# Moving recurrence steps between slots, and moving statistics and the low half of x to ScalarE and TensorE

### What is the reference?

```python
q = l2norm(silu(causal_conv1d(x @ Wq, cq_w, cq_b)))  / sqrt(d)
k = l2norm(silu(causal_conv1d(x @ Wk, ck_w, ck_b)))
v = silu(causal_conv1d(x @ Wv, cv_w, cv_b))
gate, beta = x @ Wg, sigmoid(x @ Wb)
def step(S, qkvb):                                   # for each token
    err = (v_t - einsum('bhk,bhkv->bhv', k_t, S)) * b_t
    S = S + einsum('bhk,bhv->bhkv', k_t, err)
    return S, einsum('bhk,bhkv->bhv', q_t, S)
attn = (o * rsqrt(mean(o * o) + 1e-5) * nw * silu(gate)) @ Wo
ffn(x) = dequant(mx_quantize(x)) @ dequant(mx_quantize(weight)).T + bias
x = x + layernorm(attn(layernorm(x)))                # x is (8, 2048, 512) float32
out = x + layernorm(ffn(layernorm(x)))
```

### What was edited?

The plan says with "@" where a recurrence step goes: the slots 6 to 9 with the grams have none, and the slots 10, 12, 15 and 17 have two. ScalarE sums x and the squares of its distance from the mean for the groups from the third on, and GpSimd makes mean and scale of them, in place of VectorE's statistics. TensorE subtracts x_hi from the transposed x in the bank (new items r0 and r1), and ScalarE copies the remainder to x_lo, in place of VectorE's subtraction. The first taps of both halves of the keys stand in slot 0 of ScalarE's list, ahead of the copy of u; before, they stood in slots 1 and 2. The residual rows of a group are loaded when the inverse is begun. Besides, GpSimd takes the first half of the rows' scale ahead of the norms of the keys, both squares of o stand in slot 0, and one normalisation of x1 stands ahead of the rest of its slot.

```diff
--- before.py
+++ after.py
...
-        plan = ("k1.0 k1.1 q0.0", "q0.1", "beta",
-                "", "q1.0 q1.1", "v0.0",
+        STEP = "@"
+        plan = ("@ k1.0 k1.1 q0.0", "@ q0.1", "@ beta",
+                "@ q1.0", "@ q1.1", "@ v0.0",
                 "gram0 v0.1", "gram1 v1.0", "gram2 v1.1",
-                "gram3 g0.0", "y0.0", "y0.1",
-                "y1.0", "", "y1.1 d0 d1 g0.1",
-                "f0.0", "f0.1", "f1.0",
-                "x0 x1", "f1.1", "g1.0",
-                "g1.1 k0.0", "k0.1", "")
+                "gram3 g0.0", "@ y0.a @ y0.b", "@ y0.c y0.d",
+                "@ y1.a @ y1.b", "@ y1.c", "@ y1.d d0 d1 g0.1",
+                "@ f0.a @ f0.b", "@ f0.c f0.d", "@ f1.a @ f1.b",
+                "@ x0 x1", "@ f1.c f1.d r0 r1", "@ g1.0",
+                "@ g1.1 k0.0", "@ k0.1", "@")
...
         def in_order(slots):
-            return list(dict.fromkeys(item.split(".")[0] for items in slots for item in items.replace("+", " ").split()))
+            return list(dict.fromkeys(item.split(".")[0] for items in slots for item in items.split() if item != STEP))
         def plan_of(body):
-            return plan if body < groups else last_plan if body == groups else ("",) * (3 * NC)
+            return plan if body < groups else tuple(f"{STEP} {items}" for items in last_plan) if body == groups else ("",) * (3 * NC)
+
+        def steps_in(body, slot):
+
+            counts = [items.split().count(STEP) for items in plan_of(body)]
+            return range(sum(counts[:slot]), sum(counts[:slot + 1]))
...
                    for name in names.split()}
+        bank_no.update({f"r{n}": bank_no[f"x{n}"] for n in range(2)})
...
         for n in range(2):
-            emptied[f"x{n}"] = (xlo_made, -1, n + 1)
+            emptied[f"x{n}"] = emptied[f"r{n}"] = (xlo_made, -1, n + 1)
             emptied[f"d{n}"] = (dt_made, 3, n + 1)
...
             emptied[f"gram{n}"] = (gram_made, 0, 2 * n + 2)
-        stage_of = {"x": "front", "b": "front", "k": "front", "q": "front", "v": "front",
+        stage_of = {"x": "front", "r": "front", "b": "front", "k": "front", "q": "front", "v": "front",
                     "d": "last", "f": "last", "y": "tail", "g": "front"}
...
                     else:
-                        sp.wait_ge(gated.sem, gated.after(g, NT))
+                        sp.wait_ge(inv_begun.sem, inv_begun.after(g + 2, 1))
                 sp.wait_ge(res_loaded.sem, res_loaded.after(back(g, 1), 16))
...
                 for kc in range(Q4):
-                    last = pe.transpose(b[:, P * kc:P * kc + P], x_n[:, n, P * kc:P * kc + P], ident[:])
+                    last = pe.matmul(b[:, P * kc:P * kc + P], x_n[:, n, P * kc:P * kc + P], ident[:], start=(kc == 0), stop=False,
+                                     is_transpose=True, skip_group_check=True)
                 last.then_inc(xt_full.sem, 1)
+
+            def take_high_x(g, n):
+
+                pe.wait_ge(xt_made.sem, xt_made.after(g, n + 1))
+                pe.matmul(bank[bank_no[f"x{n}"]][:].rearrange("p (c t) -> p c t", c=Q4), minus_ident16[:],
+                          x_hi[parity(g)][:, :, P * n:P * n + P], start=False, stop=True, skip_group_check=True)\
+                  .then_inc(rest_of_x.sem, 1)
...
                     return turn_x(back(g0, -1), int(name[1]), open_bank(name, i))
+                if name[0] == "r":
+                    return take_high_x(back(g0, -1), int(name[1]))
                 if name[0] == "d":
...
                     pe.wait_ge(lo_made, len(w_pieces))
-                for c in range(NC):
-                    for n, step in enumerate((read_state, solve, update)):
-                        if "back" in stages:
-                            step(g1, c)
-                        if i == 0:
-                            for name in rests_at.get(3 * c + n, ""):
-                                rest_of(name)
-                        if i == 0 and (c, n) == TURN_MAX_AT:
-                            turn_max()
-                        if i == 0 and (c, n) == SPREAD_AT:
-                            spread_max()
-
-                        for items in plan_of(i)[3 * c + n].split():
-                            if runs(items.split(".")[0], i):
-                                steps = part_of(items, i)
-                                if steps:
-                                    weave(steps)
+                for slot in range(3 * NC):
+                    if i == 0:
+                        for name in rests_at.get(slot, ""):
+                            rest_of(name)
+                    if i == 0 and slot == TURN_MAX_AT:
+                        turn_max()
+                    if i == 0 and slot == SPREAD_AT:
+                        spread_max()
+                    steps = iter(steps_in(i, slot))
+                    for item in plan_of(i)[slot].split():
+                        if item == STEP:
+                            k = next(steps)
+                            if "back" in stages:
+                                (read_state, solve, update)[k % 3](g1, k // 3)
+                        elif runs(item.split(".")[0], i):
+                            products = part_of(item, i)
+                            if products:
+                                weave(products)
...
+
+            def move_low_x(g, n):
+
+                act.wait_ge(rest_of_x.sem, rest_of_x.after(g, n + 1))
+                act.activation(x_lo[parity(g)][:, :, P * n:P * n + P],
+                               bank[bank_no[f"x{n}"]][:].rearrange("p (c t) -> p c t", c=Q4), ACT.Copy).then_inc(xlo_made.sem, 1)
...
+            def sum_x(g):
+                act.wait_ge(x_loaded.sem, x_loaded.after(g, 16))
+                act.wait_ge(x_squared.sem, x_squared.after(back(g, 1), NT))
+                for n in range(NT):
+                    act.activation(x_unused[:, n], x_in[:, n], ACT.Copy, accum_out=x_sum[:, n:n + 1]).then_inc(x_summed.sem, 1)
+
+            def square_x(g):
+                act.wait_ge(x_mean_made.sem, x_mean_made.after(g, 1))
+                for n in range(NT):
+                    act.activation(x_unused[:, n], x_in[:, n], ACT.Square, bias=x_neg[:, n:n + 1], accum_out=x_ssq[:, n:n + 1])\
+                        .then_inc(x_squared.sem, 1)
+
...
                 def front_part(n):
-                    for item, at in enumerate((1, 2, 3, 5, 7, 9)):
+                    for item, at in enumerate((0, -1, 3, 5, 7, 9)):
                         if n == at:
...
                             split_low(name)
+                    if n == 9 and ahead and g0 + 1 >= FIRST_ACT:
+                        sum_x(back(g0, -1))
+                    if n == 10 and ahead and g0 + 1 >= FIRST_ACT:
+                        square_x(back(g0, -1))
                     if n == 14 and ahead:
...
                         move_x(back(g0, -1), 1)
+                    if n == 19 and ahead:
+                        move_low_x(back(g0, -1), 0)
+                        move_low_x(back(g0, -1), 1)
                 def tail_part(n):
-                    if n in (0, 1):
-                        square_o(g2, n)
+                    if n == 0:
+                        for h in range(NT):
+                            square_o(g2, h)
                     if n in (12, 15):
...
                 def last_part(n):
-                    if n in (4, 5):
-                        norm_x1(g3, n - 4)
+                    if n == 4:
+                        norm_x1(g3, 0)
                     if n in (17, 20):
...
-                for c in range(NC):
-                    for n, step in enumerate((move_z, move_u, move_state)):
+                for slot in range(3 * NC):
+                    for k in steps_in(i, slot):
                         if rec:
-                            step(g1, c)
-                        if rec and n == 2:
-                            move_o(g1, c)
-                        if front:
-                            front_part(3 * c + n)
-                        if tail:
-                            tail_part(3 * c + n)
-                        if (end or weight_half) and 3 * c + n in (7, 8):
-                            divide_rows(g3, 3 * c + n - 7)
-                        if (end or weight_half) and 3 * c + n == 14:
-                            move_d(g3, 0)
-                            move_d(g3, 1)
-                        if (i, 3 * c + n) == (1, 20):
-                            sum_outputs()
-                        if (i, 3 * c + n) == (2, 20):
-                            sum_wf()
-                        if (i, 3 * c + n) == (3, 3):
-                            centre_wf()
-                        if end:
-                            last_part(3 * c + n)
+                            (move_z, move_u, move_state)[k % 3](g1, k // 3)
+                        if rec and k % 3 == 2:
+                            move_o(g1, k // 3)
+                    if end and slot == 5:
+                        norm_x1(g3, 1)
+                    if front:
```

(73 more changed lines are left out.)

### What does the profiler show before the change?

How to read it: one execution, slowest core, us unless ns; L and a number is a source line. 1 busy time by engine, 2 the same in 40 slices (tenths; PEclk the granted TensorE clock), 3 DMA queues, 4 the chain that set the end, 5 groups by cost and what they waited for, 6 DMA issues and landing times.

```text
span 623.1 us, 32619 instructions; the slowest of 8 cores (618.3 to 623.1 us)
## 1 busy us (share of the span) xinstructions
PE 544.4 (87%) x14354; PEld 377.7 (61%) x14354; DVE 508.8 (82%) x1247; ACT 320.7 (51%) x922; POOL 285.8 (46%) x411
## 2 busy tenths in 40 slices
PE   1998999778798988999899989998899989879995
PEld 0883677556656764577656765587557765544431
DVE  1399789998998889887989899879989799965552
ACT  2858538544745484436743484337643673323331
POOL 4016021719872457436472456345662644274241
PEclk9998999989997998999999998999999999979997
DMA  5800100200011001100110001110100010011001
GB/s 173 271 3 1 35 2 6 72 3 4 3 38 37 5 5 36 37 24 18 38 37 20 21 7 35 37 37 5 37 3 21 21 38 4 20 55 37 20 36 50
DMA packets 10323, 21.04 MB, mean 34 GB/s; under 512 B 963, under 2 KB 963, under 8 KB 10182
## 3 DMA queue, kind: packets, MB, share of 16 engines
q1 hardware_dynamic: 10182, 18.95, 9.4%
HBM read 14.75 MB, written 4.19 MB: 30 GB/s over the span
## 4 chain that ended last, share of the span: by engine, by line
PE 53%; DVE 19%; issue 12%; ACT 9%; POOL 4%; DMA 1%; POOLq 0%; SPq 0%; ACTq 0%; DVEq 0%
PE bank L664 6%; PE o_ps L615 6%; PE bank L548 6%; DVE acc L1132 6%; PE bank L549 5%; PE bank L550 5%; PE bank L684 5%; PE bank L539 5%; PE bank L605 4%; DVE outer L1219 4%; DVE inv L1223 4%; ACT grid_q L931 3%; PE state_ps L615 2%; PE chain_ps L615 2%; ACT acc L819 2%
## 5 line engine op out<-in xcount | busy, mean ns | idle before, releaser
L1132 DVE SCALAR_TENSOR_TENSOR acc<-bank,taps,acc 128x253 f32<-128x253 f32 (+2 forms) x252 | 104.0, 469 | 0.0
L1223 DVE TENSOR_TENSOR inv<-inv,outer 128x30 f32<-128x30 f32 (+14 forms) x240 | 86.8, 362 | 8.0
L1219 DVE TENSOR_TENSOR outer<-inv 128x30 f32<-128x30 f32 (+14 forms) x240 | 87.3, 364 | 6.8
L854 ACT ACTIVATE u_sb<-o_ps 128x128 f32<-128x128 f32 x64 | 17.9, 280 | 104.4 <-PE o_ps L615 104.3
L664 PE MATMUL bank<-w_o,o_gated 128*128 128x512 f32 x128 | 67.1, 642 | 1.5 <-issue 1.4
L684 PE MATMUL bank<-w_f,late_rows 128*128 128x512 f32 x128 | 64.8, 631 | 0.0
L1574 POOL TENSOR_TENSOR o_rstd<-o_var,minus_half 128x16 f32<-128x16 f32 x16 | 46.5, 2918 | 20.2 <-DVE o_var L1245 20.2
L1560 POOL TENSOR_TENSOR neg_b_gram<-neg_b_gram,mask_rows 128x256 f32<-128x256 f32 x32 | 22.7, 727 | 59.9 <-DVE neg_b_gram L1180 59.9
L1546 POOL TENSOR_TENSOR kv_tok<-v_tok,k_norm 128x1024 f32<-128x1024 f32 x8 | 15.3, 1912 | 73.5 <-issue 73.5
L931 ACT ACTIVATE grid_q<-z_q,inv_scale 128x32 fp8e4<-128x32 f32 x224 | 48.9, 311 | 0.0
L605 PE MATMUL bank<-kq 32*32 32x64 f32 x2048 | 37.6, 217 | 11.8 <-issue 11.1
(11 more groups left out here) (248 smaller groups left out, 1496.7 us busy)
## 6 DMA issues: line engine op xcount, KB each, us to landing
x_in<-in_x_dram SPq DMA_DIRECT2D x8, 512.0 KB, 3.7
late_rows<-in_x_dram SPq DMA_DIRECT2D x7, 512.0 KB, 4.0
out_dram<-late_rows SPq DMA_DIRECT2D x12, 256.0 KB, 2.2
late_rows<-in_L_attn_Wk_dram SPq DMA_DIRECT2D x4, 256.0 KB, 5.8
late_rows<-in_L_attn_Wq_dram SPq DMA_DIRECT2D x4, 256.0 KB, 8.2
late_rows<-in_L_attn_Wv_dram SPq DMA_DIRECT2D x4, 256.0 KB, 8.7
late_rows<-in_L_attn_Wg_dram SPq DMA_DIRECT2D x4, 256.0 KB, 9.4
z_q<-in_L_ffn_weight_dram SPq DMA_DIRECT2D x2, 512.0 KB, 6.9
```

Of the source, the lines that this page charges most:

```text
L1132: dve.scalar_tensor_tensor(a[:, m, lag:], b[:, m, 0:G - lag], taps_of(g)[:, t, 2 * half + m, j:j + 1], a[:, m, lag:], ALU.mult, ALU.add).t ...
L1219: dve.tensor_tensor(o, inv[:, j + 1:, j:j + 1].broadcast_to([P, n, j]), inv[:, j:j + 1, 0:j].broadcast_to([P, n, j]), ALU.mult).then_inc(s ...
L1223: dve.tensor_tensor(inv[:, j + 1:, 0:j], inv[:, j + 1:, 0:j], o, ALU.add).then_inc(s.sem, 1)
```

### What were the times without the change?

| | |
|---|---|
| time, median of 3 | 625.89 us (624.2 to 625.9) |
| profiled execution | 624.95 us, span 623.1 us on the slowest core |
| spans of the 8 cores | 618.3 to 623.1 us |
| granted TensorE clock | 0.967 to 0.978 |
| busy, TensorE (PE) | 544.4 us, 87% |
| busy, VectorE (DVE) | 508.8 us, 82% |
| busy, ScalarE (ACT) | 320.7 us, 51% |
| busy, GpSimd (POOL) | 285.8 us, 46% |
| chain that ended last | PE 53%, DVE 19%, issue 12%, ACT 9%, POOL 4% |

### What was expected?

TensorE was taken to bound the kernel, busy 61.7 of 66.3 us a body; 2 us of gaps off and 0.5 us on, 1.5 x 7 bodies, is 10 us, giving 616 us, range 604 to 631.

### Did it help?

Slower: a run takes 1.5% more time than it did.

The changed kernel took 635.8 us (median), the kernel before 625.9 us; the ratio is 1.0146, with a 95% interval of 1.0119 to 1.0172. So it is slower by about 9 us, where 10 us less were forecast. The profiled cores have spans of 628.9 to 634.2 us, against 618.3 to 623.1 us. Times are medians of all executions, a few of which ran in a slower state of the chip; the ratios, which carry the argument, compare only the others.

A forecast was written before the change was run, and what follows sets the result against it.

The forecast's parts named there:

- the one on gaps: Recurrence steps among the grams, behind ScalarE's grid copies: moving them takes 2 us of TensorE's 4.6 us gaps off a body.
- TensorE sets the time, VectorE stands close behind.: In a body of 66.3 us TensorE is busy 61.7 us, VectorE 56.6, so TensorE sets the time.
- VectorE gets 2.7 us of work less and up to 3 us of a wait for the first tap.: Per body, 2 x 0.68 us of x_lo, as much of statistics, and up to 3 of 3.41 us tap wait leave VectorE.
- 0.5 us a body for the two new products.: Two added TensorE products of 512 columns, estimated at 0.5 us a body from 0.11 us per product of 256.
- 4.4 us more on ScalarE fit on average.: Four passes of some 0.8 us and two copies of 0.6 fit on ScalarE, busy 35.8 us in a body.
- The steps leave the slots with the grid copies; 2 us of gaps come off a body.: Gram-slot steps move; two stand one product (0.95 us) apart around a 0.28 us ScalarE copy; 2 us of gaps go.
- The other side named in the prediction: Slower case, chance 0.27: emptied gram slots and bunched steps behind them cost 1.5 us more per body, giving 636 us.
- its second half: Slower case: steps bunched behind the grams find ScalarE late, with its sums and a square; no separate size.
- Its first half: Slower case: without steps to fill the gram slots, TensorE waits there for VectorE to empty banks; no separate size.
- The square that waits for GpSimd: Slower case: a ScalarE square waiting for GpSimd helps make ScalarE late for the bunched steps; no separate size.
- The start and the last 108 us hardly move.: Outside the bodies, the kernel's start and its last 108 us were to stay nearly unchanged.

### Why was the prediction wrong?

The kernel was forecast at 616 us, 10 us faster, and took 635.8 us, 1.46% slower than before. The step that failed is the one on gaps: moving the recurrence steps away from ScalarE's grid copies was to take 2 us of TensorE's waits off a body, and it made each of the four middle bodies 4.9 us longer (69.8 us, against 64.9 with one step to a slot).

**The main cause.** Before, four of the 24 recurrence steps of a body stood in the slots of the grams, where TensorE waits for VectorE anyway, and behind each step other products ran while ScalarE copied its result. The change takes them out of there and sets steps in pairs, one product apart, behind the grams. With one step put back into each slot and all else as changed, the kernel took 616.5 us, 0.9822 of the kernel before (0.9765 to 0.9879). So where the steps stand costs 20 us (3.2% of the time), and the rest of the change gives 11 us. The measured 9 us of loss are the difference.

**Of the 20 us, 9 to 10 are one wait, and the low clock beside it.** A recurrence step reads the state, solves or updates, and the solve in the first pair needs ScalarE's copy of z, the state as read. Ahead of that copy ScalarE had 7 us of grid copies of the quantised layer, a first tap of the convolution, a square and, newly, 1.2 us of sums over x. TensorE had one product of 1.1 us and then stood for about 1.9 us (2.2 in one body) in four bodies of each core. Before the change the copy of z stood directly behind the grid copies, ahead of the tap and the square. With the sums one slot later, and nothing else altered, the wait was 0.62 us and the kernel took 626.8 us, a ratio of 1.0001; with the statistics back on VectorE it took 626.1 us, 0.9986. With the sums later the waits at this place add up to 3.4 us on a core over all its bodies, and not to 8.7. In both, the granted clock comes back too: it fell to 1.2 GHz for 3.4 or 6.8 us in 29 of the 32 middle bodies of the changed kernel (four on each core), in 4 of 32 with the sums later, in 2 of 32 with the statistics on VectorE and in none with single steps. Within the changed kernel a body without the fall takes 68.9 us (3 bodies), with 3.4 us of it 69.7 (23) and with 6.8 us 70.6 (6), so one fall costs about 0.8 us, a rough figure, as few bodies stand at either end. How much of the 9 us the clock cost apart from the wait no run shows, since the two went together. In one body the solve starts after 2.21 us of idleness, and the product behind it takes 2.08 us where it takes 1.12 at 2.4 GHz. The Trainium skill says the same of the direction ("TensorE: Matmul & The Clock Gate", What's actually happening): the throttled clock is the default and activity releases it. This trace agrees in most bodies but not in every one: one body with a wait of 1.85 us kept its full clock on the profiled core.

The other 10 us are the pairs themselves and the emptied gram slots. Against the kernel with single steps, the grams were 3.8 us quicker in a body for three steps less, but the step that left the slot ahead of the first gram gave nothing (21.1 us from the k projection to the first gram with it and without it), and the two steps that came into each of the two stretches behind cost 1.6 us in one and, with the statistics back on VectorE, 2.5 us in the other. The first product of the output projection came 0.6 us later behind the grams (0.9 with the statistics on VectorE): without steps among them TensorE gets there before VectorE has left the bank, and stands for 3.9 us in total on a core, against 0.2 before the change and 0.1 with single steps. No run took this wait away by itself, and how the rest divides was not tried.

**Step by step.**

- "TensorE sets the time, VectorE stands close behind." This held, and after the change more than before: TensorE's share of the chain of work that ended last went from 53% to 67%.
- "VectorE gets 2.7 us of work less and up to 3 us of a wait for the first tap." The work fell by 2.8 us in a body. The tap wait was worth more than a guess at it: with single steps, putting the taps back behind the copy of u raised the time from 0.9822 to 0.9978 of the kernel before. A part of the wait moved on to ScalarE's tanh for beta (up to 3.7 us in a body), and 10 us of it were gained over the span.
- "0.5 us a body for the two new products." With both taken out, and the subtraction back on VectorE, the middle bodies took 69.0 us and not 69.8, and the ratio was 1.0072 and not 1.0146. So they cost 0.8 us in a body and 4.6 us in all, somewhat more than was put in, and VectorE's relief from the subtraction did not make up for it with the steps in pairs.
- "4.4 us more on ScalarE fit on average." This is where the failed step went wrong. ScalarE was busy 40 of 69 us in a body, and the sum of its work did fit; but in the 6 us in which TensorE needed its copy it was busy for all 6.00. A free share elsewhere in the body was no help: the copy of z started only when both sums ahead of it were done, 1.2 us later. The Trainium skill says of ScalarE's queue that it is strictly first in, first out ("PSUM — Partial Sum Buffer", Engine vs sequencer instructions), and the trace agrees.
- "The steps leave the slots with the grid copies; 2 us of gaps come off a body." The sign was wrong, and this is the term that failed. The grid copies (7 us) did not go away with the steps: they end just where the first pair now begins. Where a gain of 2 us had been put in, the order alone cost 4.9 us in each of the four middle bodies.
- The other side named in the prediction, steps bunched behind grams that find ScalarE late, at 636 us, is what happened in its second half. Its first half, more waiting for banks, did not come in front of the grams, where the waits fell from 11.1 to 8.7 us on the slowest core, but it did come one product later: ahead of the output projection TensorE waited 3.4 us for VectorE to leave the bank. The square that waits for GpSimd did not hold up the chain (it began 0.2 us after the start of the copy of u). That its total of 636 us met the measured 635.8 is in part luck: it named no low clock, and had 1.5 us in each of seven bodies where 2.6 us in each of four were measured.
- "The start and the last 108 us hardly move." This held: as a mean of the cores the first of the four middle bodies began 2 us sooner, and the time behind the last transposition of the inverse grew by 2 us.

The later load of the residual rows was not tried by itself.

### What carries over to other kernels?

When, as here, a serial chain hops between two engines, lay the two instruction lists side by side at the place where a link is moved to, and count what stands ahead of the link in the other engine's list; a free share of that engine over the whole body says nothing of it. In this kernel the links were cheapest where TensorE waited for something else anyway. That pairs would do no harm with more work between them is a guess that no run tried. Before giving up an offload that made a kernel slower, move it one place down the list: here the same sums, 1.2 us in a body, cost 9 us more ahead of two copies than behind them.

### What was unexpected of the hardware?

With one wait of about 2 us on TensorE, behind the grams, the granted clock went in most bodies from 2.4 to 1.2 GHz for 3.4 us, sometimes 6.8, at a cost of very roughly 0.8 us for each 3.4 us. With the wait at 0.6 us in most bodies 28 of 32 had no such fall. With steps among the grams none of the 32 had one, although TensorE was busy for only 12.1 of 15 us in the stretch of the grams. The first of these lines shows it, from the kernel with one step to a slot (length, busy us of TensorE, its weight loads, VectorE, ScalarE and GpSimd, clock, DMA):

```profile
354.00:369.00 15.00, 12.11 (x463) 10.06 (x464) 12.76 (x33) 12.78 (x50) 5.18 (x6) 1.00 0.02 4
369.00:380.00 11.00, 11.00 (x276) 5.62 (x275) 10.35 (x29) 5.30 (x17) 7.55 (x15) 1.00 0.16 51
```
